# The second half of a layer normalisation moves from VectorE to ScalarE, between two projection copies

## What was changed

In the full steps that have a graph after them (steps 1 to 6), DVE no longer normalises the second half of x2. It computes only the shift, minus the mean times the inverse deviation, for those four tiles. ScalarE applies it as four activations with a bias and a scale, between its copies of q and v. Mask tile 1 of the following graph, which stood between these copies, is made after v. The first half of x2, the first step and the step of the last graph are as before.

```diff
+            def normalise_late_x2(g):
+                act.wait_ge(shift1_made, g.count(1))
+                for t in range(T // 2, T):
+                    ins = act.activation(x2[:, t, :], x2[:, t, :], ACT.Identity, bias=shift[:, t:t + 1],
+                                         scale=rstd[:, 1, t:t + 1])
+                ins.then_inc(normed[1], 1)
...
                     make_maskb(following, [0])
                     take_group(kind, following, "q", 0)
+                    normalise_late_x2(g)
+                    take_group(kind, following, "v", 0)
                     make_maskb(following, [1])
-                    take_group(kind, following, "v", 0)
                     make_maskb(following, [2, 3])
...
+            def shift_late_x2(g):
+                ts = slice(T // 2, T)
+                dve.wait_ge(rstd_made[1], g.count(2, 2))
+                dve.wait_ge(normed[2], g.before().count(2, 2))
+                dve.scalar_tensor_tensor(shift[:, ts], meanvar[:, 1, ts, 1], -1.0, rstd[:, 1, ts], ALU.mult, ALU.mult)\
+                    .then_inc(shift1_made, 1)
...
                 norm_apply(1, g, x2, 0)
                 if kind == "full" and more:
+                    shift_late_x2(g)
                     cast_q(following)
-                if kind == "full" and more:
                     layer3_out(kind, o, 1)
-                norm_apply(1, g, x2, 1)
+                else:
+                    norm_apply(1, g, x2, 1)
```

More of the change, by code:

```diff
@@ L249, in gnn_kernel @@
         shift_made = sem("shift_made")
+        shift1_made = sem("shift1_made")
         widened = {n: sem(f"{n}_widened") for n in ("agg1", "agg3")}
```

## The computation

```python
def reference(x, adj, ...):            # x 8x1024x128, adj 8x1024x1024
    x = _layernorm(x + _L0_gnn_ref(x, adj, Wq, bq, Wk, Wv, bv))   # masked attention, one head
    x = _layernorm(x + _L1_gnn_ref(x, adj, W, b))                 # mean over neighbours, Linear, leaky ReLU
    x = _layernorm(x + _L2_gnn_ref(x, adj, W, a))                 # graph attention, 4 heads
    x = _layernorm(x + _L3_gnn_ref(x, adj, B))                    # normalised adjacency, Linear
    return x

def _layernorm(x, eps=1e-05):
    m = jnp.mean(x, -1, keepdims=True)
    v = jnp.var(x, -1, keepdims=True)
    return (x - m) / jnp.sqrt(v + eps)
```

## The kernel as it stood

| | |
|---|---|
| time, median of 3 runs | 854.04 us (854.03 to 854.42) |
| profiled execution, its own time | 852.56 us |
| span of the profile | 850.8 us |
| busy: TensorE, DVE, ScalarE, GpSimd | 808.2, 706.7, 618.5, 295.2 us |
| chain that ended last | TensorE 85%, DVE 9%, issue 3%, ScalarE 2% |
| mean granted TensorE clock | 0.989 of full speed |

### Its profile

One profiled execution on the slowest core, in us unless ns is written; L12 is line 12 of the kernel. 1 busy time (PEld: TensorE's weight loads), 2 busy tenths in 40 slices (PEclk: granted clock), 3 DMA queues, 4 the chain that ended last, 5 costly groups with the idle time before them and its releaser, 6 DMA issues.

```text
span 850.8 us, 25413 instructions
## 1 busy us (share of the span) xinstructions
PE 808.2 (95%) x10860; PEld 672.6 (79%) x10875; DVE 706.7 (83%) x1639; ACT 618.5 (73%) x736; POOL 295.2 (35%) x309
## 2 busy tenths in 40 slices
PE   6988999999999999999999999999999999996895
PEld 3765799867997689867998679976899679983794
DVE  5438887999879897989979898799879989796995
ACT  4755784987769785787768877597758977686862
POOL 0222541336223432326313362144423253225502
PEclk9999999999999999999999999999999999999898
DMA  7953127570469426491474704684154912660110
GB/s 277 180 121 68 55 76 103 100 150 17 117 95 143 107 73 110 68 178 50 125 104 86 164 1 127 102 139 111 50 126 58 193 52 76 96 108 26 51 29 25
DMA packets 167137, 83.70 MB, mean 98 GB/s; under 512 B 136656, under 2 KB 153808, under 8 KB 167024
## 3 DMA queue, kind: packets, MB, share of 16 engines
q1 hardware_dynamic: 159488, 66.87, 38.4%
q0 software_dynamic: 7392, 14.68, 10.0%
q10 hardware_dynamic: 144, 0.52, 0.2%
HBM read 58.85 MB, written 4.33 MB: 74 GB/s over the span
## 4 chain that ended last, share of the span: by engine, by line
PE 85%; DVE 9%; issue 3%; ACT 2%; DMA 0%; POOL 0%; POOLq 0%; DVEq 0%; ACTq 0%
PE ring L1331 22%; PE Z L1295 13%; PE ring L1261 13%; PE Z L1348 13%; PE ring L1308 11%; PE ring L1255 3%; PE ring L1364 3%; DVE ring L815 2%; PE ring L1196 2%; PE ring L1182 2%; ACT qT L655 1%; DVE x L993 1%; DVE cmat L868 1%; PE ring L1220 1%; PE Z L1331 1%
## 5 line engine op out<-in xcount | busy, mean ns | idle before, releaser
L682 ACT ACTIVATE steps<-sjrow,steepsi 128x1024 bf16<-128x1024 f32 x256 | 274.5, 1138 | 92.4 <-DVE cmat L868 70.2
L868 DVE TENSOR_TENSOR cmat<-steps,adj 128x1024 f16<-128x1024 bf16 x184 | 155.9, 892 | 35.8 <-PE ring L1331 21.4
L1295 PEld LDWEIGHTS Z<-vv,probs 128*128 128x128 f32 x1024 | 123.2, 192 | 21.4 <-issue 17.2
L1331 PE MATMUL ring<-vparts,cmat 128*128 128x66 bf16 x4224 | 134.8, 193 | 0.1
L1331 PEld LDWEIGHTS ring<-vparts,cmat 128*128 128x128 f16 x4224 | 133.3, 97 | 0.4 <-issue 0.2
L1261 PE MATMUL ring<-qT,xT 128*128 128x512 f32 x256 | 124.3, 608 | 0.6 <-DVE smax L815 0.6
L1295 PE MATMUL Z<-vv,probs 128*128 128x129 f32 x1024 | 123.4, 275 | 0.0
L504 POOL TENSOR_SCALAR vareps<-meanvar 128x4 f32<-128x4 f32 x64 | 14.7, 229 | 253.6 <-DVE meanvar L889 253.6
L698 ACT ACTIVATE probs<-ring 128x1024 f32<-128x1024 f32 x64 | 65.4, 1022 | 50.8 <-PE ring L1261 43.9
L1308 PE MATMUL ring<-vparts,adj 128*128 128x132 bf16 x1536 | 94.0, 222 | 0.0
L1308 PEld LDWEIGHTS ring<-vparts,adj 128*128 128x128 f16 x1536 | 93.3, 96 | 0.1
(11 more groups left out here) (133 smaller groups left out, 1305.0 us busy)
## 6 DMA issues: line engine op xcount, KB each, us to landing
sjrow<-sj_rows SPq DMA_DIRECT2D x31, 512.0 KB, 4.1
adj<-in_adj_dram POOLq DMA_DIRECT2D x14, 1024.0 KB, 11.1
cmat<-in_adj_dram SPq DMA_DIRECT2D x8, 512.0 KB, 7.7
x<-in_x_dram SPq DMA_DIRECT2D x8, 512.0 KB, 4.2
out_dram<-x SPq DMA_DIRECT2D x16, 256.0 KB, 2.4
xT<-in_xT_dram SPq DMA_DIRECT2D x7, 512.0 KB, 4.8
adjT<-adj SPq DMA_TRANSPOSE x64, 3.5
cmat<-adj SPq DMA_TRANSPOSE x56, 4.3
```

The lines of the kernel that those rows point to most:

```text
L682: act.activation(steps[:, n % STEPS, :], sjrow[:, h % 2, :], ACT.Relu, bias=steepsi[:, t, h:h + 1], scale=STEEP).then_inc(step_made, 1)
L868: dve.tensor_tensor(c_of[:, t, :], steps[:, n % STEPS, :], adjs[o.parity][:, t, :], ALU.min)\
L1295: last = pe.matmul(zq[:, q, 0:D + 1], probs[:, n % 2, j, q * P:(q + 1) * P], vv[:, kt, :], start=kt == 0 and q % 2 == 0, stop=kt == T - 1, ...
L1331: last = pe.matmul(s[:, jt, 0:VW], c_of[:, t, jt * P:(jt + 1) * P], vparts[:, t, h, part, :], start=t == 0 and part == 0, stop=t == T - 1 ...
```

## On the chip

Change in run time: +1.4%.

The changed kernel took 866.08 us (median of 4 runs, 865.42 to 868.04) against 854.03 us before, a ratio of 1.0138 (95% interval 1.0125 to 1.0151). The forecast was 860.0 us, in a range of 857.8 to 861.6 us. The direction was right and the size only half of what came. The profiled execution took 866.59 us.

The account below looks back on a forecast made before the run. The prediction took TensorE's wait for the x2T copy to bound each step turn: 1.04 us plus about 0.05 us for v, less 0.1 us slack, is 1.0 us; six turns make 854.04 + 6 = 860.0 us, range 857.8 to 861.6 us.

Parts of the forecast that it names:

- What bounds the turn: Step turn: TensorE waits for other engines, then the chain is almost all TensorE, so moving the first score product moves the end.
- The v copy hardly moves: ScalarE between q and v: four normalising calls of 1.64 us replace a 1.04 us mask tile and 0.53 us idle; about 0.05 us later.
- The x2T copy goes back by 1.04 us, with almost no slack behind it: ScalarE after v: mask tile 1 now precedes the x2T copy, moving it from 374.07 to about 375.1 us; slack under 0.1 us.
- allowance of 0.1 us for slack: Path from x2T copy through wh products to guard product: 0.1 us of slack subtracted from each turn's delay.
- Six turns cost 6 us: Six step turns: 1.04 us and about 0.05 us for v, less 0.1 us slack, is 1.0 us each, 6 us in all.
- The other side: Rival at the turn: DVE's maxima, not the x2T copy, hold it; 0.25 us lead counts six times, giving 852.5 us.
- a lead of 0.25 us: DVE's fourth row maximum: maxima could start about 0.6 us earlier, but waiting for mask tile 1 leaves about 0.25 us.

## Afterwards

### Why the prediction had the direction right and half of the size

The main cause of the 12.05 us is the place of one mask tile in ScalarE's order (ScalarE makes the tiles of the next graph's mask). With the normalisation between ScalarE's copies of q and v, two projections of the next graph, mask tile 1 went behind v, and three mask tiles instead of two stood between the v copy and the x2T copy. The x2T copy takes the transposed x2 to where TensorE multiplies it by layer 2's weights (the wh products). It came 1.04 us later in each of the six turns between two steps (a turn is told here from the first product of q to the first score product), TensorE waited 2.20 us for it in place of 1.07, and in four of the six turns of the profiled run its clock then fell to half. The proof is the old kernel with mask tile 1 alone moved behind v, and the normalisation left on DVE: 866.78 us against 855.07 us. Conversely, the changed kernel with mask tile 3 moved behind the x2T copy took 856.09 us, which can't be told from the old one's 855.07 us.

- **What bounds the turn: right.** The prediction said that TensorE waits for the other engines at the turn and that the chain is TensorE's own after it. The turns grew by 11.91 us in sum, of 13.7 us between the spans of the two profiled executions; the medians are 12.05 us apart.
- **The v copy hardly moves: right.** It was put at about 0.05 us later; it started 4.60 us after q's first product, for 4.59 us before. The four normalising calls of 1.64 us in all took the place of a mask tile and of 0.53 us of idle time.
- **The x2T copy goes back by 1.04 us, with almost no slack behind it: right.** Turns that kept the full clock grew from 12.92 to 13.96 us. The allowance of 0.1 us for slack was not seen.
- **"Six turns cost 6 us": wrong, and this is the step that failed.** It took a turn's loss to be the delay of the copy and everything behind it to run at its old speed. The rows gave away that TensorE's wait would about double, from 1.07 us, but what a longer wait does to its clock had no term in the sum. In four turns the clock fell behind it: the sixteen wh products took 2.77 to 3.76 us in place of 2.09, and these turns were 15.15 to 15.62 us long in place of 13.96. That is 5.67 us, nearly as much again as the forecast loss. With TensorE multiplying the identity during the same wait, the clock stayed full in all six turns, and the kernel took 861.80 us against 855.07 us: 6.7 us, close to the forecast's 6.
- **The other side, that DVE's row maxima and not the x2T copy hold the turn: refuted for the changed kernel.** DVE takes these maxima of the guard scores plus the mask, and the prediction gave the fourth one a lead of 0.25 us. It started 9.60 us after q's first product for 9.73 us before, so the lead was 0.13 us, since the second maximum had to wait for mask tile 1. The turn was 1.04 us longer all the same. What a lead of the maxima would give with the copy back in its place is not shown. In the changed kernel with mask tile 3 behind the copy the turns stayed at 12.92 us, though DVE had 5.3 us less to do in the six of them; but the fourth maximum, which needs that tile, had no lead there and started at 9.76 us.

The Trainium skill's page "TensorE: Matmul & The Clock Gate" (section "What's actually happening") says that a gate ahead of the array passes all of the clock's pulses or half of them, 2.4 or 1.2 GHz, by how busy TensorE has lately been. The runs agree: the granted clock in the turns is full or half (0.50 from 280 to 282 us in the changed kernel), it fell behind the 2.20 us wait in four turns of six, and it stayed full in six of six when the wait was filled with products.

What was not tried is the normalisation of x2's second half placed behind the old order, after v and mask tile 1; whether any place for it on ScalarE gains time stays open. The runs only show that its place between q and v costs nothing that can be told (856.09 for 855.07 us) as long as the x2T copy keeps its own.

### What to carry to other kernels

When work moves between engines, list what it pushes back in the order of the engine that takes it, and look for a copy that TensorE is already waiting for: here the moved work was harmless and the displaced mask tile cost 12 us. The tile had filled a hole: with it moved alone, ScalarE stood idle for 1.56 us ahead of the v copy in place of 0.53, and the copy came no earlier. Where a change makes a wait of TensorE longer, price the products behind it at either clock level from the rows of the profile, not only at the level of the kernel before. Two cheap experiments part such causes: the order alone without the moved work, and the same wait filled with idle products.

### What the hardware showed that was not expected

One and the same wait did not always cost the same. In the profiled run of the changed kernel TensorE waited 2.20 us in all six turns, with the same products ahead of it; the clock fell in four and held in two, and why it held in these two stays open. In the four the sixteen products behind the wait took 3.76, 3.75, 3.12 and 2.77 us in place of 2.09, so the clock fell sooner in some turns and later in others. With mask tile 1 alone moved behind v in the old kernel, the wait was 2.11 us in all six, and the clock fell in five. With waits of 1.07 us (before) and 1.17 us (the changed kernel with mask tile 3 behind the x2T copy) it held in all six. So in this kernel a wait twice as long was enough to put the clock at risk, and a turn cost 1.04 us more where it held and 2.2 to 2.7 us more where it fell.
